# Transposes in the 64-row form through the ring of bank pairs, in sweeps of 128, 128 and 256 samples

**Trace summary.** How to read it: one execution, slowest core, us unless ns; L and a number is a source line. 1 busy time by engine, 2 the same in 40 slices (tenths; PEclk the granted TensorE clock), 3 DMA queues, 4 the chain that set the end, 5 groups by cost and what they waited for, 6 DMA issues and landing times.

```text
span 251.0 us, 3968 instructions
## 1 busy us (share of the span) xinstructions
PE 222.7 (89%) x1688; PEld 137.0 (55%) x1688; DVE 152.2 (61%) x154; ACT 21.5 (9%) x51; POOL 121.5 (48%) x133
## 2 busy tenths in 40 slices
PE   0024689999999999999999999999999999999896
PEld 0003465655555655655547865565655565565484
DVE  0001275677878788788763246778877976878300
ACT  2000010000000100000101211000001000000012
POOL 5777777777777777777777777700000000000000
PEclk9999999999999999999999999999999999999999
DMA  6999811111111111111111111100000000000000
GB/s 237 402 394 397 288 26 30 26 26 29 26 30 26 29 26 26 29 26 29 26 26 29 26 26 29 26 5 4 0 3 0 3 0 0 3 0 3 0 0 0
DMA packets 6594, 14.51 MB, mean 58 GB/s; under 512 B 2721, under 2 KB 2849, under 8 KB 6322
## 3 DMA queue, kind: packets, MB, share of 16 engines
q1 hardware_dynamic: 2482, 10.07, 10.5%
q0 software_dynamic: 4096, 4.20, 8.7%
HBM read 14.26 MB, written 0.00 MB: 57 GB/s over the span
## 4 chain that ended last, share of the span: by engine, by line
PE 86%; POOL 6%; issue 3%; DMA 3%; ACT 0%
PE y_ps L430 49%; PE z_ps L447 24%; POOL x_rows L256 6%; PE y_ps L462 6%; PE t_ps L410 4%; PE y_ps L477 3%; DMA x_rows<-tbl_dram,ids_sb 2%; PE y_ps L488 1%; DMA ids_sb<-ids_dram 1%; ACT h_t L309 0%; ACT x_t L286 0%; ACT y_sb L316 0%
## 5 line engine op out<-in xcount | busy, mean ns | idle before, releaser
L356 DVE TENSOR_TENSOR prod<-y_ps,x_t 128x1024 f32<-128x1024 f32 (+1 forms) x122 | 134.0, 1149 | 75.1 <-PE y_ps L430 75.1
L256 POOL DMA_INDIRECT x_rows<-tbl_dram,ids_sb x128 | 121.0, 945 | 40.1 <-issue 38.7
L430 PE MATMUL y_ps<-x_t,k_sb 64*128 64x256 f32 x1024 | 130.0, 396 | 4.4 <-issue 2.6
L430 PEld LDWEIGHTS y_ps<-x_t,k_sb 64*128 64x128 f32 x1024 | 97.7, 191 | 41.6 <-issue 20.0
L447 PE MATMUL z_ps<-prod,pick 128*32 128x512 f32 x496 | 62.3, 598 | 0.0
L410 PE MATMUL t_ps<-ident,x_rows 128*128 128x128 f32 x64 | 14.9, 317 | 20.9 <-DMA x_rows<-tbl_dram,ids_sb 20.9
L447 PEld LDWEIGHTS z_ps<-prod,pick 128*32 128x32 f32 x496 | 13.9, 109 | 30.5 <-issue 24.5
L286 ACT ACTIVATE x_t<-t_ps 128x256 f32<-128x256 f32 x32 | 12.3, 384 | 173.7 <-PE t_ps L410 173.7
L410 PEld LDWEIGHTS t_ps<-ident,x_rows 128*128 128x128 f32 x64 | 6.9, 149 | 33.3 <-issue 22.8
L462 PE MATMUL y_ps<-z_sb,w_sb 128*128 128x256 f32 x64 | 14.3, 382 | 0.7 <-issue 0.7
L462 PEld LDWEIGHTS y_ps<-z_sb,w_sb 128*128 128x128 f32 x64 | 12.0, 190 | 3.5 <-issue 1.9
(11 more groups left out here) (9 smaller groups left out, 1.1 us busy)
## 6 DMA issues: line engine op xcount, KB each, us to landing
k_sb<-kpairs_dram SPq DMA_DIRECT2D x3, 896.0 KB, 15.3
x_rows<-tbl_dram,ids_sb POOLq DMA_INDIRECT x128, 2.5
k_sb<-kpairs_dram SPq DMA_DIRECT2D x3, 640.0 KB, 9.2
k_sb<-kpairs_dram SPq DMA_DIRECT2D x2, 768.0 KB, 12.7
k_sb<-kpairs_dram SPq DMA_DIRECT2D x2, 512.0 KB, 5.5
k_sb<-kpairs_dram SPq DMA_DIRECT2D x1, 1024.0 KB
w_sb<-w_dram SPq DMA_DIRECT2D x1, 1024.0 KB
w_sb<-w_dram SPq DMA_DIRECT2D x1, 512.0 KB
```

Source lines behind the costliest of these rows:

```text
L256: nc.gpsimd.indirect_dma_start(x_rows[:, c, f * EMB:(f + 1) * EMB], None, tables[f], bass.IndirectOffsetOnAxis(ap=ids_sb[:, c, f:f + 1], a ...
L356: nc.vector.tensor_tensor(prod[:, at:at + u.size].rearrange("p (j r n) -> p j r n", j=2, r=u.r), y_ps[:, slot, :, 0:half].rearrange("p j ( ...
L430: last = nc.tensor.matmul(y_ps[:, slot, bank, i * w:(i + 1) * w], k_sb[rows, at * P:(at + 1) * P], x[rows, k, :], start=True, stop=True, t ...
```

**Starting point.**

| | before |
|---|---|
| median of 3 runs | 253.37 us (253.35 to 253.45) |
| profiled execution, its own time | 252.79 us |
| its span in the trace | 251.0 us |
| TensorE matmuls, busy | 222.7 us, 89% |
| TensorE weight loads, busy (they overlap the matmuls) | 137.0 us, 55% |
| VectorE, busy | 152.2 us, 61% |
| GpSimd, busy | 121.5 us, 48% |
| ScalarE, busy | 21.5 us, 9% |
| chain that ended last | TensorE 86%, GpSimd 6%, issue 3%, DMA 3% |

**Task.**

```python
e = jnp.stack([tbl_0[ids[:, 0]], ..., tbl_31[ids[:, 31]]], axis=1)        # 512 x 32 x 64
row_idx, col_idx = np.triu_indices(32, k=1)
z = jnp.einsum('bpe,fpe,bpf->bp', e[:, row_idx, :], kernel, e[:, col_idx, :])
h = jnp.concatenate([z, dense_ctx], axis=1)                               # 512 x 512
h = jnp.maximum(h @ W_top1 + b_top1, 0.0)
h = jnp.maximum(h @ W_top2 + b_top2, 0.0)                                 # 512 x 256
return h @ W_top3
```

**Change tried.** The samples go through in three sweeps of 128, 128 and 256. A couple is transposed into a bank pair of the ring, as a use of the ring of its own, in the two groups of 64 rows that the contraction uses: the rows of samples 0 to 63 and 64 to 127 of a tile go to the two banks, and ScalarE puts them together when it copies them. The bank that this frees becomes a second bank for the sums. A second copy of the first layer's weights, ordered for the 128-sample sweeps, is loaded (`KINDS` has two entries).

```diff
--- before.py
+++ after.py
@@ -23,7 +23,7 @@
 STRIPS = P // STRIP
 
 
-SWEEPS = ((0, 2), (2, 2))
+SWEEPS = ((0, 1), (1, 1), (2, 2))
 WIDTHS = [n * P for _, n in SWEEPS]
 KINDS = sorted(set(WIDTHS))
 
@@ -165,6 +165,7 @@
 
     uses = []
     for n in range(len(UNITS)):
+        uses += [("couple", couples_before(s, k)) for s, k in TRANSPOSES_AT[n]]
         uses.append(("unit", n))
         if n in LAYER1_AFTER:
             uses.append(("layer1", LAYER1_AFTER[n]))
@@ -208,8 +209,7 @@
         y_sb = sb("y_sb", [1, BATCH])
 
         y_ps = ctx.enter_context(nc.psum_tensor("y_ps", [P, Y_SLOTS, 2, BANK], F32))
-        z_ps = ctx.enter_context(nc.psum_tensor("z_ps", [P, BANK], F32))
-        t_ps = ctx.enter_context(nc.psum_tensor("t_ps", [P, BANK], F32))
+        z_ps = ctx.enter_context(nc.psum_tensor("z_ps", [P, 2, BANK], F32))
 
         def x_of(s):
 
@@ -282,14 +282,18 @@
 
             def keep_couple(s, k):
 
-                act.wait_ge(transposed, couples_before(s, k) + 1)
-                nc.scalar.activation(x_of(s)[:, k, :], t_ps[:, 0:WIDTHS[s]], COPY).then_inc(x_ready, 1)
+                n, slot = couples_before(s, k), SLOT["couple", couples_before(s, k)]
+                act.wait_ge(transposed, n + 1)
+                nc.scalar.activation(
+                    x_of(s)[:, k, :].rearrange("p (c h n) -> p c h n", h=2, n=EMB),
+                    y_ps[:, slot, :, 0:WIDTHS[s] // 2].rearrange("p h (c n) -> p c h n", n=EMB),
+                    COPY).then_inc(x_ready, 1)
 
             def keep_block(i):
 
                 b = BLOCKS[i]
                 act.wait_ge(summed, max(n for n, at in ENDS_BLOCK.items() if at == i) + 1)
-                nc.scalar.activation(z_sb[0:b.rows, i, :], z_ps[0:b.rows, :], COPY).then_inc(z_ready, 1)
+                nc.scalar.activation(z_sb[0:b.rows, i, :], z_ps[0:b.rows, i % 2, :], COPY).then_inc(z_ready, 1)
 
             def layer1(s):
 
@@ -392,6 +396,8 @@
                 kind, n = BEFORE.get(use, (None, None))
                 if kind == "unit":
                     pe.wait_ge(prod_done, n + 1)
+                if kind == "couple":
+                    pe.wait_ge(x_ready, n + 1)
                 if kind == "layer1":
                     pe.wait_ge(h1_ready, H1T * (n + 1))
                 if kind == "layer2":
@@ -401,14 +407,17 @@
 
             def transpose(s, k):
 
+
                 c0, w = SWEEPS[s][0], SWEEPS[s][1]
+                n, slot = couples_before(s, k), SLOT["couple", couples_before(s, k)]
                 pe.wait_ge(gathered[s][k], 16 * 2 * w)
-                before = couples_before(s, k)
-                if before:
-                    pe.wait_ge(x_ready, before)
+                wait_for_banks("couple", n)
                 for c in range(w):
-                    last = nc.tensor.transpose(t_ps[:, c * P:(c + 1) * P],
-                                               x_rows[:, c0 + c, k * P:(k + 1) * P], ident[:, :])
+                    for h in range(2):
+                        rows = slice(h * EMB, (h + 1) * EMB)
+                        last = nc.tensor.transpose(
+                            y_ps[:, slot, h, c * EMB:(c + 1) * EMB], x_rows[rows, c0 + c, k * P:(k + 1) * P],
+                            ident[rows, rows], tile_position=(h * EMB, 0))
                 last.then_inc(transposed, 1)
 
             def contract(n):
@@ -438,14 +447,15 @@
                 b = BLOCKS[block_of(first)]
                 at = places(b.groups)
                 pe.wait_ge(prod_done, unit_of_group(end - 1) + 1)
-                if first == b.first and block_of(first):
-                    pe.wait_ge(z_ready, block_of(first))
+                if first == b.first and block_of(first) > 1:
+
+                    pe.wait_ge(z_ready, block_of(first) - 1)
                 for g in range(first, end):
                     strip, place = at[g - b.first]
                     ends = all(c != strip for c, _ in at[g - b.first + 1:])
                     from_ = g % RING * BANK
                     last = nc.tensor.matmul(
-                        z_ps[strip * STRIP:(strip + 1) * STRIP, :],
+                        z_ps[strip * STRIP:(strip + 1) * STRIP, block_of(first) % 2, :],
                         pick[:, STRIP - 2 - 2 * place:2 * STRIP - 2 - 2 * place], prod[:, from_:from_ + BANK],
                         start=(place == 0), stop=ends, tile_position=(0, strip * STRIP))
                 last.then_inc(summed, 1)
```

**Outcome.** New time over old: 1.036, so slower.

The record's median over four runs is 263.12 us; one of the four, 562.13 us, ran in a slow state, and the others (261.48, 262.59 and 263.64) have a median of 262.59 us, which every difference below uses. The kernel before takes 253.36 us (253.32 to 253.45): a ratio of 1.036, 95% interval 1.031 to 1.042. The forecast was 247 us. The profiled execution took 262.59 us with a span of 260.8 us.

What follows compares the result with a forecast made beforehand. TensorE was taken to set the end, waiting for gathered rows before about 30 us. Terms: 253.4 - 11 + 5 + 2 - 5 + 4 = about 248 us; forecast 247 us, range 236 to 259.

Steps and rivals of the forecast that it cites:

- Contractions wait sooner for VectorE: Ring: each of 48 couples holds one of three bank pairs until ScalarE has copied it, delaying contractions: +4 us.
- the strongest way to slower: Narrow sweeps: loads don't overlap at 128 columns, 191 ns per step instead of 127, +33 us; slower overall had 0.29.
- The earlier start: Start: couples arrive every 2.5 us instead of 5.0, halving some 23 us lost waiting for gathered rows: -11 us.
- Narrow contractions: Two narrow sweeps: matmuls half as wide cost half if weight loads keep up; +5 us for imperfect overlap.
- the reading of two loads under way, then four: Weight loads after a pause, at 141.35 and 141.45 us: a load holds the array for only some 0.1 us.
- A third pass of the dense layers: Dense layers: three sweeps mean a third pass, +2 us.
- The 64-row form: Transposes, 14.9 us and nearly all on the chain: no change of form to drain, -5 us.

Runs made afterwards that it cites:

- the sweeps alone: The kernel before with only its sweeps changed to 128, 128 and 256, transposes still in the 128-row form in their own bank: 254.47 us, ratio 1.0037.
- Keeping TensorE busy: The changed kernel with 53 extra identity matmuls of 128 columns ahead of the first seven couples, results unused: 261.82 us, ratio 1.0336 to the kernel before.

**Why the prediction was wrong.**

The main cause of the outcome is the place that each couple now takes in the ring of three bank pairs. With the 128-row transposes merely moved from a bank of their own into the ring, at the same sweeps and places, the kernel went from 254.47 to 267.93 us, +13.5 us. With the changed kernel's couples moved behind the sums, where VectorE has had time to empty the ring, it went from 262.59 to 245.3 us; the same move without the ring made the kernel slower (254.47 to 259.13 us), as couples that stand together there wait 7.2 us for their one bank. Matmuls that wait for VectorE add up to 14.4 us in the changed kernel, none before, and 3.0 us with the couples moved. Not all of that gain is shown to be the ring's: 10.8 us of the 16.2 between the profiled spans are less idle time of TensorE, 5.4 us less busy time.

Point by point:

- **"Contractions wait sooner for VectorE: +4 us."** This is the step that failed. The mechanism was named, but its size was given without following one couple through the ring, and no rival went by it: the strongest way to slower was said to be the weight loads. TensorE fills a unit in about 0.9 us (four in 3.67) and VectorE empties it in 1.2 us, so TensorE lives on its lead of three units until the next sums give VectorE time. A couple takes one unit of that lead: the unit after it waits for the second unit back instead of the third (in one couple of the last sweep TensorE stood idle for 0.61 us before it), and later units can wait again. Among the contractions of the last sweep, eight of nine couples were followed by such a wait: the next contraction started 0.63 to 1.17 us after the first transpose (counted in the trace), against 0.12 to 0.17 us where nothing had to be waited for. In the kernel before TensorE was busy without a gap there, so nothing returns this time. Measured: +13.5 us instead of +4.
- **The earlier start, -11 us.** The direction held, the size did not: the second term that was mis-sized. Waits for gathers fell by 20.9 - 13.7 = 7.2 us. Half of the start was never halved: the first transposes began at 10.56 instead of 12.49 us, for the list of indices, two gathers and their landing come first in any case. And TensorE ran at half speed until 30.2 us (32.8 us in the kernel before), so that work brought forward took nearly twice as long. An eighth of the contraction was done at 49.6 instead of 53.7 us, by a count of its columns in the trace: a lead of 4.1 us at that mark, and 1.6 us at the mark of a quarter, where the ring had already cost some. With the sweeps alone and no ring the lead was 2.3 and 1.9 us. Keeping TensorE busy raised the clock early and brought 0.8 us, within the noise. How the rest of the 11 us divides was not isolated.
- **Narrow contractions, +5 us.** Sound. The 1024 narrow instructions cost 74.5 us where as many columns in wide ones cost 63.6 us; some of the 10.9 us is the half speed of the start. With TensorE kept busy, and so at full speed for all but the first 8 us, they cost 69.7 against 63.6 us, +6.1 us. At full speed 16 narrow instructions took 1.16 us and 8 wide ones, the same columns, 1.13 us. So the reading of two loads under way, then four, was right: the load of 191 ns does overlap, and the rival that priced it at +33 us did not come.
- **A third pass of the dense layers, +2 us.** Sound: their three groups of matmuls went from 14.3 + 7.3 + 2.0 = 23.6 to 14.8 + 7.7 + 2.2 = 24.7 us, +1.1 us. Sixteen more couples had no term at all: with the sweeps alone the transposes' busy time went from 14.9 to 18.5 us.
- **The 64-row form, -5 us.** The number came out (267.93 to 262.59 us, -5.3 us), in part by luck. From the last contraction before a couple of 256 samples to the first behind it (starts of matmuls in the trace) the 64-row form took 0.33 us instead of 0.67 where nothing was waited for, which was one couple of the last sweep. At the eight others VectorE sets the time, and both forms took the same to 0.01 us, between 0.84 and 1.40 us. And of the 5.7 us between the two profiled spans, 3.5 were there before 40 us, where TensorE ran at half speed until 36.1 us with the 128-row form and until 30.2 us with the other; whether the form has a part in that is not shown. Nor were the 14.9 us of transposes nearly all on the chain that ended last: it held 4.3% of 251.0 us of them, 10.8 us.

The forecast's terms add up to 248.4 us; the forecast of 247 has no term for the difference. The sum, as measured: the sweeps +1.3 us (253.15 to 254.47, an interval that holds zero), the ring +13.5, the form -5.3, together 9.5 us where the change measured 9.2. The first holds the earlier start, the narrow contractions, the dense layers and 16 more couples together, which the forecast had at -4. With the couples behind the sums the kernel took 245.3 us, within the forecast's range of 236 to 259: what the forecast had too low was above all the price of where the couples stand.

**What to carry to other kernels.**

A short use of a shared ring of buffers can cost the bottleneck engine not its own length but one buffer of lead; follow one such use through the ring, naming which earlier use must be released and when, before giving it a price. Put such uses where the consumer has just caught up (here behind the sums: 245.3 us against 262.6). A buffer of its own, even with a slower form of the work, can beat a badly placed use of the ring: 254.5 against 262.6 us.

**What the runs showed of the hardware.**

TensorE began at half speed and stayed there although it was busy: between 20 and 30 us the changed kernel's matmuls were busy 8.10 of 10 us, and 16 narrow instructions took 2.08 us, against 1.16 us later. The page's clock row reads 1.00 (2.4 GHz) for that stretch too, but the trace's record of the clock begins only at 30.2 us, and the durations before it are those of the lower level, 1.2 GHz. The kernel before is no different: its clock row is full throughout, but its record begins at 32.8 us, and 8 wide instructions took 2.08 us at 23.9 us against 1.13 us later. With the extra matmuls at the start the record begins at 7.7 us. The Trainium skill, "TensorE: Matmul & The Clock Gate", Part 1, says that 1.2 GHz is the default state and that activity releases the engine to 2.4 GHz; the trace agrees in the two speeds, 2.08 against 1.16 us. A clock row that reads full at the start of a span is to be checked against the length of equal instructions.

Switching form has a price of its own. Behind the last contraction of 256 columns the next contraction starts after 0.22 us, a transpose in the same 64-row form after 0.21 us, and one in the 128-row form after 0.31 us. Behind a batch of sums the next matmul, whether contraction or transpose, started 0.52 us after the last one of the sums, in the kernels before and after alike, where the rounds of four sums follow each other after 0.43 us.
